# Scores moved next to weights times values, values projected in eight pieces, masks and exponentials one step later

### Which function is being tuned?

```python
def attn(x, Wq, bq, Wk, bk, Wv, bv, Wo, bo):       # 16 heads, Q_DIM = V_DIM = 64
    Q, K, V = x @ Wq + bq, x @ Wk + bk, x @ Wv + bv   # each split in heads
    scores = einsum('bhid,bhjd->bhij', Q, K)
    band = abs(j - i) <= 64
    columns = where(band, scores, 0.0)             # outside the band a score counts as 0
    out = softmax(columns, axis=-1) @ V
    return out @ Wo + bo
x = x + layernorm(attn(layernorm(x)))
x = x + layernorm(ffn(layernorm(x)))
```

### What was edited?

Each step projects one quarter of a tile's values (256 columns), where four of the eight steps projected a half (512 columns). TensorE's scores move from behind the query and key projection to the end of the step, right ahead of weights times values. VectorE masks the scores of the step before, ahead of its other work, and its normalisers and the copy of values go ahead of the lo parts. ScalarE does the exponentials of the step before, ahead of the hi parts. One buffer of the first chunks gets a place of its own.

```diff
--- before.py
+++ after.py
@@ -411,7 +411,9 @@
 
 
 
-ITEMS = [("qk", (2, 0)), ("qk",), ("qk",), ("qk", (2, 1)), ("qk",), ("qk",), ("qk", (3, 0)), ("qk", (3, 1))]
+QUARTERS = 4
+VQ = HD // QUARTERS
+ITEMS = [("qk", (2 + p // QUARTERS, p % QUARTERS)) for p in range(PAIRS)]
 ITEMS_FLAT = [i for step in ITEMS for i in step]
 CHUNK_V = len(ITEMS_FLAT) - PAIRS
 
@@ -436,6 +438,7 @@
         s = sb("s", [P, SLOTS, 4, WIN])
         pt = sb("pt", [P, 2, 4 * P])
         ot = hi_lo("ot", [P, PAIRS, CHUNK])
+        diag_at = nc.sbuf_base - 4 * (PAIRS - 4) * CHUNK
         r, rt = keep["r"], keep["rt"]
         y = sb("y", [P, 2, E])
         m = sb("m", [P, SLOTS, 4])
@@ -474,7 +477,7 @@
         bo_row, last_row = keep["bo_row"][:, :], keep["last_row"][:, :]
         xsum_cols = {part: keep["xsum", part][:, :, :].rearrange("p k b -> p (k b)") for part in ("hi", "lo")}
         DIAG = BATCH * PAIRS * GROWS
-        diag = v[:, 3, VH:VH + DIAG]
+        diag = nc.alloc_sbuf_tensor_at("diag", [P, DIAG], F32, offset=diag_at)[:, :]
         diag_part = {part: ot[part][:, PAIRS - 2:PAIRS, :].rearrange("p c t -> p (c t)")[:, 0:DIAG] for part in ("hi", "lo")}
 
 
@@ -573,13 +576,13 @@
                                                 start=(n + k == 0), stop=(n == 2 and k == KE - 1))
                 return last
 
-            def project_v(dst, half, tile, xp):
+            def project_v(dst, quarter, tile, xp):
 
                 at = HALF if tile % 2 else HALF + P
                 for n, (a, b) in enumerate(THREE):
                     for k in range(KE):
                         last = nc.tensor.matmul(dst, xnt[a][:, xp, k, at:at + P],
-                                                w["v", b][:, k, half * VH:(half + 1) * VH],
+                                                w["v", b][:, k, quarter * VQ:(quarter + 1) * VQ],
                                                 start=(n + k == 0), stop=(n == 2 and k == KE - 1))
                 return last
 
@@ -647,17 +650,17 @@
                         project_t(item_bank(n)[:, 0:CHUNK], "q", p, xp, slice(0, CHUNK))
                         last = project_t(item_bank(n)[:, CHUNK:2 * CHUNK], "k", p, xp, slice(HALF, XW))
                     else:
-                        tile, half = what
+                        tile, quarter = what
                         if tile == 3:
                             pe.wait_ge(xnt_lo, xnt_count(st.c + 1))
-                        last = project_v(item_bank(n)[:, :], half, tile, (st.cp + tile // 3) % 2)
+                        last = project_v(item_bank(n)[:, 0:VQ], quarter, tile, (st.cp + tile // 3) % 2)
                     last.then_inc(proj_mm, 1)
 
             def weights_times_values(st):
 
                 pe.wait_ge(pt_a, st.k + 1)
                 pe.wait_ge(pt_b, st.k + 1)
-                pe.wait_ge(v_done, v_count(st.c, 0 if st.p < PAIRS // 2 else 1))
+                pe.wait_ge(v_done, v_count(st.c, st.p // 2))
                 if reached(st.k, 1):
                     pe.wait_ge(ot_lo, st.k)
                 t = 2 * st.cp
@@ -779,7 +782,6 @@
                     transpose_weights(behind)
                 if full:
                     projections(st, True)
-                    scores(st)
                 else:
                     last_output_projection(kk)
                 if full and st.p in X_AT:
@@ -798,6 +800,8 @@
                     turn_sums(TURN_AT.index(kk))
                 if in_first(i) and kk == G_AT:
                     make_g()
+                if full:
+                    scores(st)
                 if reached(behind.k, 0) and (full or kk < LAG):
                     weights_times_values(behind)
 
@@ -869,7 +873,7 @@
                 nc.scalar.copy(xnt["hi"][:, cp, half, :], ps_misc[:, 0:XW]).then_inc(xnt_hi, 1)
 
             def step(i, kk, full=True):
-                st, behind, out = Step(i, kk), Step(i, kk - LAG), Step(i, kk - LAG - 1)
+                st, masked_now, behind, out = Step(i, kk), Step(i, kk - 1), Step(i, kk - LAG), Step(i, kk - LAG - 1)
                 late = reached(behind.k, 0) and (full or kk < LAG)
                 n = first_item(st.p)
                 if full and st.p == WO_AT and reached(st.c, 1):
@@ -888,6 +892,11 @@
                     if reached(behind.k, 1):
                         act.wait_ge(pv_mm, behind.k)
                     nc.scalar.copy(pt[:, 0, :], ps_pt[0][:, :]).then_inc(pt_a, 1)
+                if reached(masked_now.k, 0) and (full or kk == 0):
+                    slot = masked_now.pos % SLOTS
+                    act.wait_ge(neg_m_done, masked_now.k + 1)
+                    nc.scalar.activation(em[:, slot, :], neg_m[:, slot, :], ACT.Exp).then_inc(em_done, 1)
+                    exponentials(masked_now).then_inc(exp_done, 1)
                 if full and st.p in X_AT:
                     x_hi(st.c + 1, 1 - st.cp, X_AT.index(st.p))
                 if full and st.p == RT_AT and reached(st.c, 1):
@@ -901,10 +910,6 @@
                     p = (st.p + 1) % PAIRS
                     to_hi(q["hi"][:, (st.pos + 1) % 2, :], item_bank(n)[:, 0:CHUNK], bq[:, p:p + 1])
                     keys_hi(item_bank(n), p, st.cp if st.p < PAIRS - 1 else 1 - st.cp).then_inc(hi_done, 1)
-                    slot = st.pos % SLOTS
-                    act.wait_ge(neg_m_done, st.k + 1)
-                    nc.scalar.activation(em[:, slot, :], neg_m[:, slot, :], ACT.Exp).then_inc(em_done, 1)
-                    exponentials(st).then_inc(exp_done, 1)
                 if in_first(i) and kk == 0:
 
                     for b in range(BATCH):
@@ -1012,8 +1017,8 @@
                 nc.vector.tensor_tensor(rt[mid, :], bank_now[mid, 0:CHUNK], rt[mid, :].bitcast(F32),
                                         ALU.subtract).then_inc(rt_done, 1)
 
-            def values_out(bank_now, tile, half):
-                nc.vector.tensor_copy(v[:, tile % 4, half * VH:(half + 1) * VH], bank_now[:, :]).then_inc(v_done, 1)
+            def values_out(bank_now, tile, quarter):
+                nc.vector.tensor_copy(v[:, tile % 4, quarter * VQ:(quarter + 1) * VQ], bank_now[:, 0:VQ]).then_inc(v_done, 1)
 
             def mask(st):
 
@@ -1080,12 +1085,18 @@
                 last.then_inc(y_norm, 1)
 
             def step(i, kk, full=True):
-                st, behind, out = Step(i, kk), Step(i, kk - LAG), Step(i, kk - LAG - 1)
+                st, masked_now, behind, out = Step(i, kk), Step(i, kk - 1), Step(i, kk - LAG), Step(i, kk - LAG - 1)
                 late = reached(behind.k, 0) and (full or kk < LAG)
                 n = first_item(st.p)
                 if full and st.p == WO_AT:
                     dve.wait_ge(misc_mm, misc_x(st.c + 1, 1))
                     normalise_x(st.c + 2)
+                if reached(masked_now.k, 0) and (full or kk == 0):
+                    if kk == 1:
+                        dve.wait_ge(edge_first, 16 * (i + 1))
+                    if kk == PAIRS + 1:
+                        dve.wait_ge(edge_last, 16 * (i + 1))
+                    mask(masked_now)
                 if late:
 
                     dve.wait_ge(pt_mm, 2 * behind.k + 2)
@@ -1096,31 +1107,27 @@
                     dve.wait_ge(ot_hi, out.k + 1)
                     nc.vector.tensor_tensor(ot["lo"][:, out.p, :], ps_o[:, 0:CHUNK],
                                             ot["hi"][:, out.p, :].bitcast(F32), ALU.subtract).then_inc(ot_lo, 1)
-                before = Step(i, kk - 1)
-                if reached(before.k, 0) and (full or kk == 0):
-                    normalisers(before)
+                if not full and kk == 0:
+                    normalisers(masked_now)
                 if full:
-                    if kk == 0:
-                        dve.wait_ge(edge_first, 16 * (i + 1))
-                    if kk == PAIRS:
-                        dve.wait_ge(edge_last, 16 * (i + 1))
-                    mask(st)
                     if st.p in X_AT:
                         x_lo(st.c + 1, 1 - st.cp, X_AT.index(st.p))
                     if st.p == RT_AT and reached(st.c, 1):
                         rt_low(st.c, ps_misc)
 
+                    for m_, what in enumerate(ITEMS[st.p][1:], n + 1):
+                        dve.wait_ge(proj_mm, item_count(st.c, m_))
+                        if reached(st.c, 1):
+
+                            dve.wait_ge(pv_mm, PAIRS * (st.c - 1) + 2 * what[1] + 2)
+                        values_out(item_bank(m_), 2 * st.cp + what[0], what[1])
+                    if reached(masked_now.k, 0):
+                        normalisers(masked_now)
                     dve.wait_ge(hi_done, qk_count(st.k + 1))
                     p = (st.p + 1) % PAIRS
                     to_lo(q["lo"][:, (st.pos + 1) % 2, :], item_bank(n)[:, 0:CHUNK], bq[:, p:p + 1],
                           q["hi"][:, (st.pos + 1) % 2, :])
                     keys_lo(item_bank(n), p, st.cp if st.p < PAIRS - 1 else 1 - st.cp).then_inc(lo_done, 1)
-                    for m_, what in enumerate(ITEMS[st.p][1:], n + 1):
```

(5 more changed lines are left out.)

### What did one profiled run look like?

The page is one execution under the profiler, slowest core; times in us unless marked ns, Lnnn a source line. Parts: engine busy times, 40 slices in busy tenths (PEclk is TensorE's granted clock), DMA queues, the critical chain, the costliest instruction groups (busy, mean ns, idle before and its releaser), DMA issues. The chain is left out here.

```text
span 1025.8 us, 25400 instructions
## 1 busy us (share of the span) xinstructions
PE 972.4 (95%) x8061; PEld 817.1 (80%) x8061; DVE 774.8 (76%) x2974; ACT 613.0 (60%) x1915; POOL 420.1 (41%) x788
## 2 busy tenths in 40 slices
PE   5899999998999999999999999999999997999996
PEld 3577878887878788878887888788878886889895
DVE  5776686868686868686868686868686868688885
ACT  4265665666566657565656565657565657565553
POOL 3433353434353534343434353434343533144445
PEclk9899999999999999999999999999999999899999
DMA  9000000000000000000000000000000002010101
GB/s 329 20 2 4 5 2 2 3 2 5 2 3 2 6 2 3 1 6 2 3 1 6 2 3 2 5 2 3 2 5 2 2 2 93 1 41 20 41 20 42
DMA packets 15404, 17.86 MB, mean 17 GB/s; under 512 B 2892, under 2 KB 14181, under 8 KB 15256
## 3 DMA queue, kind: packets, MB, share of 16 engines
q1 hardware_dynamic: 14552, 13.88, 4.1%
q10 hardware_dynamic: 704, 2.17, 0.5%
HBM read 11.74 MB, written 4.19 MB: 16 GB/s over the span
## 5 line engine op out<-in xcount | busy, mean ns | idle before, releaser
L1212 POOL TENSOR_SCALAR s<-s,neg_em,inv 128x256 f32<-128x256 f32 x512 | 278.4, 559 | 0.1
L863 ACT ACTIVATE s<-s,neg_m 128x256 f32<-128x256 f32 x512 | 252.3, 494 | 0.0
L1209 POOL TENSOR_TENSOR r<-em,inv 128x12 f32<-128x12 f32 x128 | 26.8, 210 | 447.8 <-DVE inv L1044 447.8
L1027 DVE CUSTOM_DVE_ANT_0 s<-ps_s,masks 128x256 f32<-128x256 f32 x512 | 186.6, 421 | 21.5 <-issue 21.5
L1094 DVE COPY pt<-ps_row 128x512 f32<-128x512 f32 x128 | 87.6, 684 | 80.0 <-PE ps_row L612 79.9
L667 PE MATMUL ps_row<-pt,v 128*64 128x128 f32 (+1 forms) x1536 | 139.4, 316 | 7.9 <-ACT pt L890 7.4
L667 PEld LDWEIGHTS ps_row<-pt,v 128*64 128x64 f32 x1536 | 91.4, 136 | 59.5 <-issue 28.9
L906 ACT ACTIVATE em<-neg_m 128x4 f32<-128x4 f32 x128 | 26.4, 206 | 161.6 <-DVE neg_m L1032 160.6
L863 ACT ACTIVATION_READ_ACCUMULATOR s<-s,neg_m 128x1 f32 x512 | 95.6, 187 | 0.0
L1097 DVE TENSOR_TENSOR ot_lo<-ps_row,ot_hi 128x256 fp32r<-128x256 f32 x128 | 53.7, 420 | 54.2 <-ACT ot_hi L884 53.7
L612 PE MATMUL ps_pt<-ident,s 128*128 128x128 f32 x512 | 83.1, 285 | 10.3 <-issue 10.1
(11 more groups left out here) (264 smaller groups left out, 2539.0 us busy)
## 6 DMA issues: line engine op xcount, KB each, us to landing
x_res<-in_x SPq DMA_DIRECT2D x8, 512.0 KB, 10.3
out<-f_y SPq DMA_DIRECT2D x16, 256.0 KB, 2.1
raw_k<-in_wk ACTq DMA_DIRECT2D x1, 1024.0 KB, 7.9
raw_v<-in_wv SPq DMA_DIRECT2D x1, 1024.0 KB, 9.9
raw_q<-in_wq ACTq DMA_DIRECT2D x1, 1024.0 KB, 11.4
raw_o<-in_wo SPq DMA_DIRECT2D x1, 1024.0 KB, 10.4
f_int_gate<-in_w_gate SPq DMA_DIRECT2D x1, 768.0 KB, 4.9
f_int_up<-in_w_up SPq DMA_DIRECT2D x1, 768.0 KB, 6.7
```

Of the source, the lines that this page charges most:

```text
L863: last = nc.scalar.activation(s[:, slot, u, :], s[:, slot, u, :], ACT.Exp, bias=neg_m[:, slot, u:u + 1], accum_out=total[:, slot, u:u + 1])
L1027: nc.vector.tensor_tensor_reduce(out=s[:, slot, u, :], in0=ps_s[h][:, tile * WIN:(tile + 1) * WIN], in1=masks[:, MASK_AT[2 * st.cp + tile] ...
L1212: last = nc.gpsimd.tensor_scalar(s[:, slot, u, :], s[:, slot, u, :], neg_em[:, slot, u:u + 1], inv[:, slot, u:u + 1], ALU.add, ALU.mult)
```

### How fast was the old version?

| | |
|---|---|
| median of 3 executions | 1025.23 us (1023.22 to 1025.86) |
| the profiled execution's own time | 1027.54 us |
| its span in the profile | 1025.8 us |
| TensorE busy, products | 972.4 us, 95% |
| TensorE busy, loading weights | 817.1 us, 80% |
| VectorE busy | 774.8 us, 76% |
| ScalarE busy | 613.0 us, 60% |
| GpSimd busy | 420.1 us, 41% |
| granted clock of TensorE | 0.989 |

### Did it help?

Change in run time: +5.0%.

The changed kernel takes 1076.34 us (median; 1073.52 to 1077.34) against 1025.44 us for the kernel before in the same measurement: a ratio of 1.0497, 95% interval 1.047 to 1.0523, so some 51 us slower. The profiled span is 1075.4 us.

A forecast was written before the change was run, and what follows sets the result against it. A VectorE and ScalarE loop of 5.65 us a step was taken as the bound. A chunk, 5.35 + 33.9 + 4.2 + 4.2 + 5.8 = 53.4 us, loses 3.4; 51 over 15 chunks, cut to 43, gave 1068 us (1035 to 1092).

The forecast's parts named there:

- the ring: Loop of VectorE and ScalarE in one step: mask, exponentials, hi parts, lo parts, next mask; forecast at 5.65 us.
- TensorE does not set the pace: In light steps VectorE and ScalarE set it; TensorE would need about 5.05 us a step, about 47.6 a chunk.
- The shared bank: All q and k items fall on one bank, so the next projection waits for key_lo; no separate size given.
- Extras on the ring: Per chunk: x and rt parts 2.3 us, statistics 1.2, y's normalisation 0.7; 4.2 in all.
- A chunk from 50.0 to 53.4 us: Sum over one chunk of attention, 3.4 us more than before; over some 15 chunks 51 us.
- 43 in place of 51 us: Discount on the summed loss over some 15 chunks, as some extras may hide behind each other.
- The values' projection in eight pieces costs nothing: On TensorE, twice six products of 256 columns at 0.12 us cost the same 1.5 us as six of 512.
- Scores beside weights times values: On TensorE, transposes of x and r no longer split the two; a small gain, no separate size given.
- the opposite outcome: If the loop overlaps better, TensorE sets 48 to 48.5 us a chunk, kernel near 1000 us; chance of faster 0.12.

### Why was the prediction right?

The forecast was 1068 us (1035 to 1092) and a slower kernel; the median is 1076.34, 5% slower.

The main cause of the outcome is the order of work on ScalarE and VectorE. Within one step VectorE masks, ScalarE does the exponentials and only behind them the hi parts of queries and keys, and VectorE makes the lo parts behind those and masks again behind them. That ring takes 5.43 us in a plain step, and everything else that stands on it adds to it. With hi and lo parts put ahead of exponentials, normalisers and the copy of values, and all the rest of the change kept, the kernel took 1031.66 us beside 1027.36 for the kernel before: 45 of 51 us gone. With only y's statistics and normalisation moved off the ring it took 1053.39 us.

**TensorE does not set the pace, and could do a step in about 5.05 us, a chunk of eight steps in 47.6.** Borne out. With the ring opened, by hi and lo parts put first, a chunk inside the loop's body takes 48.15 us, of which TensorE's products fill 47.4; before the change it took 48.96. The forecast's own terms, eight steps of 5.05 and 5.8 for the output projection, give 46.2; where its other 1.4 us come from it does not say. The Trainium skill, Perfetto Trace Analysis, section "Identifying the Most-Contended Engine", warns that the busy share of matrix products is no good measure of how close TensorE is to its limit. The trace agrees: the products are busy for 91% of a kernel whose pace two other engines set.

**The ring becomes 1.71 (mask to exponentials) + 2.08 (exponentials) + 0.85 (hi parts) + 1.0 (lo parts) = 5.65 us.** Right in its members, 0.2 too long: the first three were measured at 1.70, 2.08 and 0.85; the lo parts, of which the next mask starts before the last has ended, take 0.80, not 1.0. The 1.71 was read from a step in which the negation of the maxima took 0.17 us. In most steps before the change it took some 0.45, and a usual turn was 5.21 us, not the 4.92 of that step. After the change it takes 0.17 in the plain steps, for which the forecast gave no reason: that part of the sum was luck.

**The shared bank makes the next projection wait for key_lo.** True, but not the main cause. With the banks exchanged from step to step the kernel took 1069.39 us, and the ratio to before fell from 1.0497 to 1.0398: 7 to 10 us of 51. The steps kept their lengths but for the one with the output projection. The Trainium skill, Perfetto Trace Analysis, section "Matmuls" (under Optimizing Tensor Performance), says that independent groups should rotate through PSUM banks so that emptying one overlaps with filling the other. It holds here for those 7 to 10 us. Where only ScalarE's order was put back, the shared bank stood on a ring of 5.96 us and the kernel took 1123.87 us; what separate banks would give there was not measured.

**Extras on the ring (x and rt parts, statistics and normalisation of y) 4.2 us a chunk.** Right: over the plain turn of 5.43 us, the five steps that have them measure 1.22 (statistics), 0.64 (normalisation), 0.75 and 0.76 (x; the second 0.85 behind a crossing of the loop) and 0.88 (rt), in all 4.2 to 4.3.

**A chunk from 50.0 to 53.4 us, 3.4 more, and 51 us over 15 chunks.** The means of 14 chunks are 50.0 and 53.1. But the 50.0 holds the crossings from one pass of the loop to the next, and the 53.4 is a sum without them. A chunk without a crossing went from 48.96 to 52.13, so the sum was 1.3 too long, six turns of the ring at 0.22, and it left out that a crossing adds 1.9 to 2.7 us to every second chunk. The two errors nearly cancel, and that the 51 us came so close to the measured 51 is in part luck: the chunks give 42.8 of the 49.6 us of the profiled executions, and the start and the last chunk of the attention the rest.

**43 in place of 51 us, because "some of the extras may hide behind each other".** This step was off. None hid; all five show up in the turns, as measured above. The sum as worked out was better than its discount.

**The values' projection in eight pieces costs nothing.** Wrong in the old order: put alone into the kernel before, the pieces cost 16.5 us (1043.89 us, ratio 1.015). With the pieces and hi and lo parts first, chunks are 0.8 us shorter than before, which speaks against such a cost in every order. What of the 16.5 is left inside the 51 us was not measured apart.

**Scores beside weights times values help TensorE a little.** The direction holds: with the scores put back alone the kernel took 1096.64 us, some 18 to 20 us more. But the trace puts much of that on VectorE rather than on TensorE's own work: the values come later, VectorE's wait for them rose from 8.0 to 39.1 us between 400 and 745 us, and the turn behind the output projection from 5.44 to 6.1.

The tail: the opposite outcome was put at near 1000 us, if TensorE set the pace at 48 to 48.5 us a chunk. With the ring opened chunks reached 48.15 and the kernel still took 1031.66, as a chunk with a crossing from one pass of the loop to the next took 3 to 6 us more than one inside, 28.8 us at six crossings, where it was 14.5 before the change. The forecast had no term for the crossings.

### What carries over to other kernels?

In a kernel whose engines run fixed orders, list for one step what each engine does ahead of the operation that others wait for, and walk the ring until it closes: here mask, exponentials, hi parts, lo parts, mask. Its length is a lower bound on the step, however idle each engine looks, and small jobs on it (statistics, a normalisation) count, while the same jobs a few places away left the turns at 5.43 us. Change the orders of engines that feed each other together: putting back one of two cost 47 us where putting back both gained 45.

### What did the runs show of the hardware that was not expected?

TensorE's clock at a loop crossing. In the kernel with hi and lo parts put ahead of exponentials and normalisers, TensorE was idle for 3.00 us at a crossing and then had a granted clock of 0.50 for about 6 us; in the last 3 of these VectorE was busy for 0.55 us and ScalarE for 0.81. In the kernel before, the same place shows

```profile
447.09 0.65 PE L612 MATMUL ps_pt<-ident,s 128*128 128x128 f32 x4 [1.74 <-issue]
```

and a clock of 1.00 after it. Six crossings of the kernel with hi and lo parts first tell what the low clock costs. One, behind 2.98 us of idle time, kept a clock of 1.00 (245 to 251 us), and its chunk took 3.2 us more than one inside the body. Three had the low clock for about 3 us and took 4.5 to 4.8 more, and two had it for 6 to 7 us and took 5.8 to 6.0 more. The changed kernel has idle times of 2.71 to 3.07 us at its crossings and the low clock at all of them (0.50 from 576 to 579 us), yet they add only 1.9 to 2.7 us. That a part disappears there in the ring's own waits is likely but was not tested. The Trainium skill, TensorE: Matmul & The Clock Gate, Part 1, calls the throttled state the default one and says that activity releases it. The traces agree in part: the low clock came with idle times at crossings, of 3.00 us as above, and not at the 1.74 us before, but one of 2.98 us passed without it, so the idle time of the crossing alone does not decide. Why that idle time grew from 1.74 to about 3 us was not tried.

The small negation of the maxima (128x4) took 422 ns on average between 400 and 745 us before and 200 ns after. In the changed kernel those that ran while GpSimd scaled weights took 0.23 to 0.34 us and the others 0.17. Before, most ran beside GpSimd and took 0.44 to 0.50, though a few beside it took 0.17. The change moved most of them to times when GpSimd is idle, and as they are on the ring, a turn is shorter by some 0.2 us on average than it would be with the old durations; no run varied this by itself.
